# Spreading two affine rows over 128 partitions: two fp32r products of a split operand in place of one fp32 product

**Profiler page.** The page is one execution under the profiler, slowest core; times in us unless marked ns, Lnnn a source line. Parts: engine busy times, 40 slices in busy tenths (PEclk is TensorE's granted clock), DMA queues, the critical chain, the costliest instruction groups (busy, mean ns, idle before and its releaser), DMA issues.

```text
span 128.8 us, 2530 instructions
## 1 busy us (share of the span) xinstructions
PE 122.8 (95%) x966; PEld 106.7 (83%) x966; DVE 101.9 (79%) x244; ACT 67.8 (53%) x102; POOL 59.5 (46%) x79
## 2 busy tenths in 40 slices
PE   6989999999999999899999999979999999999991
PEld 6966888888788887689968768858899899999990
DVE  0059989798989799869896995998899959995631
ACT  3000476996999361596137548886654565630000
POOL 1006030018470153167239999998899890200000
DMA  4999991020000300000000000000001100112212
GB/s 136 314 375 402 419 404 66 0 66 18 0 0 0 87 3 5 0 0 5 0 0 0 0 3 5 0 0 3 5 0 41 41 30 16 41 41 81 73 54 81
DMA packets 4620, 9.06 MB, mean 70 GB/s; under 512 B 640, under 2 KB 2688, under 8 KB 4352
## 3 DMA queue, kind: packets, MB, share of 16 engines
q1 hardware_dynamic: 4608, 8.90, 19.5%
HBM read 6.80 MB, written 1.57 MB: 65 GB/s over the span
## 4 chain that ended last, share of the span: by engine, by line
PE 53%; DVE 26%; DMA 6%; POOL 6%; issue 3%; ACT 3%; SPq 2%; DVEq 0%; ACTq 0%; POOLq 0%
PE psum L431 18%; PE psum L437 7%; PE psum L559 7%; PE psum L560 6%; DMA embed<-embed_in 6%; DVE bn_stats L1012 6%; PE psum L588 4%; PE psum L473 3%; POOL bn_rstd L890 3%; DVE up_sign L1028 2%; DVE g_stats L1078 2%; DVE down_sign L1034 2%; PE psum L446 2%; POOL h L897 2%; DVE gT_lo L1092 2%
## 5 line engine op out<-in xcount | busy, mean ns | idle before, releaser
L431 PE MATMUL psum<-down_sign,gT_hi 128*128 128x256 f32 x96 | 23.6, 286 | 0.0
L431 PE MATMUL psum<-down_sign,gT_lo 128*128 128x256 f32 x96 | 23.3, 283 | 0.0
L559 PE MATMUL psum<-up_sign,x2T_hi 128*128 128x512 f32 x48 | 19.8, 413 | 0.1
L772 ACT ACTIVATE gT_hi<-psum,columns 128x512 fp32r<-128x512 f32 x24 | 15.2, 688 | 8.3 <-PE psum L437 8.3
L560 PE MATMUL psum<-up_sign,x2T_low 128*128 128x512 f32 x48 | 18.9, 393 | 0.0
L431 PEld LDWEIGHTS psum<-down_sign,gT_lo 128*128 128x128 f32 x96 | 18.4, 191 | 0.1
L431 PEld LDWEIGHTS psum<-down_sign,gT_hi 128*128 128x128 f32 x96 | 18.3, 191 | 0.1
L1092 DVE SCALAR_TENSOR_TENSOR gT_lo<-psum,columns,gT_hi 128x512 fp32r<-128x512 f32 x24 | 16.8, 740 | 1.4 <-ACT gT_hi L772 1.4
L767 ACT ACTIVATE g<-psum 128x1024 f32<-128x1024 f32 x12 | 12.3, 1026 | 6.4 <-PE psum L560 5.3
L1078 DVE BATCH_NORM_STATS2 g_stats<-g 128x6 f32<-128x512 f32 x24 | 15.2, 675 | 0.0
L740 ACT ACTIVATE act_qkv<-psum,bn_shift,bn_slope 128x512 f32<-128x512 f32 x18 | 12.8, 788 | 4.1 <-DVE bn_shift L1046 4.1
(11 more groups left out here) (99 smaller groups left out, 250.4 us busy)
## 6 DMA issues: line engine op xcount, KB each, us to landing
embed<-embed_in SPq DMA_DIRECT2D x6, 384.0 KB, 6.9
out<-h SPq DMA_DIRECT2D x12, 128.0 KB, 1.7
h<-text_in SPq DMA_DIRECT2D x2, 512.0 KB, 6.5
w_up<-w_up_in SPq DMA_DIRECT2D x1, 1024.0 KB, 9.5
w_down<-w_down_in SPq DMA_DIRECT2D x1, 1024.0 KB, 11.5
w_qkv<-w_qkv_in SPq DMA_DIRECT2D x1, 512.0 KB, 8.3
w_qkv<-w_qkv_in SPq DMA_DIRECT2D x1, 256.0 KB, 7.6
w_proj<-w_proj_in SPq DMA_DIRECT2D x1, 256.0 KB, 11.7
```

The costliest lines, as they stand in the source:

```text
L431: last = pe.matmul(dst, stationary, moving, start=(i == 0), stop=(i == len(pairs) - 1))
L559: pe.matmul(bank, x2T_hi[:, k, at], w, start=(k == 0), stop=False)
L772: act.activation(gT_hi[s % 2][:, c, :], full(("gT", c, order[s])), ACT.Copy, scale=ln_w[:, c:c + 1])\
```

**Starting point.**

| what | value |
|---|---|
| time, median of 3 runs | 130.87 us (130.64 to 131.08) |
| profiled execution | 130.61 us, of which the span of the trace is 128.8 us |
| TensorE matmuls (PE) busy | 122.8 us, 95% of the span |
| VectorE (DVE) busy | 101.9 us, 79% |
| ScalarE (ACT) busy | 67.8 us, 53% |
| GpSimd (POOL) busy | 59.5 us, 46% |
| chain that ended last | PE 53%, DVE 26%, DMA 6%, POOL 6%, issue 3%, ACT 3% |

**Computes.**

```python
def _absmean_core(W):
    gamma = jnp.mean(jnp.abs(W)) + EPS
    Ws = W / gamma
    return jnp.sign(Ws) * jnp.minimum(jnp.round(jnp.abs(Ws)), 1.0), gamma

h = jnp.einsum('btd,hd->bth', x, absmean(W_fc))     # 256 -> 1024
h = jax.nn.gelu(h, approximate=False)
h = layernorm(h, ln_w, ln_b)
return jnp.einsum('bth,dh->btd', h, absmean(W_proj))  # 1024 -> 256
```

**Patch.** ScalarE, after the preload of the gelu table, copies `row_parts` to a new fp32r tile `row_parts_hi`. VectorE, after `second_norm(2)` and ahead of `x2_lo(1)`, writes the difference of the two as fp32r to `row_parts_lo`. TensorE then spreads the rows by two fp32r products with ones that add up in the same bank, instead of one fp32 product. Two semaphores tie the new instructions, and two tiles of 4 x 512 numbers are placed in front of `rows`.

```diff
--- before.py
+++ after.py
@@ -223,6 +223,8 @@
         minus_half, _, _ = place("minus_half", [P, GROUP_TILES])
 
         row_parts, _, _ = place("row_parts", [4, 2, DIM])
+        row_parts_hi, _, _ = place("row_parts_hi", [4, 2, DIM], fp32r)
+        row_parts_lo, _, _ = place("row_parts_lo", [4, 2, DIM], fp32r)
         rows, _, _ = place("rows", [P, 2, DIM])
         row_weights, _, _ = place("row_weights", [P, HIDDEN_CHUNKS, 4], fp32r)
         norm_stats, _, _ = place("norm_stats", [P, 2, TILES, 6])
@@ -321,6 +323,7 @@
         h2_ready, h2_shifted = sem("h2_ready"), sem("h2_shifted")
         row_weight_hi_ready, row_weight_ready = sem("row_weight_hi_ready"), sem("row_weight_ready")
         row_parts_ready, rows_ready = sem("row_parts_ready"), sem("rows_ready")
+        row_parts_hi_ready, row_parts_lo_ready = sem("row_parts_hi_ready"), sem("row_parts_lo_ready")
         g_ready = sem("g_ready")
         g_stat, g_moment = sem("g_stat"), sem("g_moment")
         g_var_ready, g_rstd_ready = sem("g_var_ready"), sem("g_rstd_ready")
@@ -681,9 +684,10 @@
             transpose_x2(2)
             up_tile(0, 3)
             bank = claim(("rows",))
-            pe.wait_ge(row_parts_ready, 2)
-            pe.matmul(bank, ones[0:4, :], row_parts[:, :, :].rearrange("r a d -> r (a d)"), start=True, stop=True)\
-                .then_inc(bank_full[BANK[("rows",)]], 1)
+            pe.wait_ge(row_parts_hi_ready, 1)
+            pe.wait_ge(row_parts_lo_ready, 1)
+            matmuls(bank, [(ones[0:4, :].bitcast(fp32r), part[:, :, :].rearrange("r a d -> r (a d)"))
+                           for part in (row_parts_hi, row_parts_lo)]).then_inc(bank_full[BANK[("rows",)]], 1)
             up_tile(1, 0)
             transpose_x2(3)
             for i in range(GROUP_TILES):
@@ -823,6 +827,8 @@
             for part in range(4):
                 att_hi(1, part)
             act.preload_act_table(ACT.Gelu)
+            act.wait_ge(row_parts_ready, 2)
+            act.activation(row_parts_hi[:, :, :], row_parts[:, :, :], ACT.Copy).then_inc(row_parts_hi_ready, 1)
             x2_hi(0)
             normalise(1)
             x2_hi(1)
@@ -1213,6 +1219,9 @@
             residual(2)
             residual(3)
             second_norm(2)
+            dve.wait_ge(row_parts_hi_ready, 1)
+            dve.tensor_tensor(row_parts_lo[:, :, :], row_parts[:, :, :], row_parts_hi[:, :, :].bitcast(fp32), ALU.subtract)\
+                .then_inc(row_parts_lo_ready, 1)
             x2_lo(1)
             second_norm(3)
             residual(4)
```

**Forecast.** The prediction took TensorE to set the pace around the change, with the replaced product on the chain that ended last. 0.59 us gained and nothing paid took 130.87 to 130.28, rounded to 130.3 us, range 130.0 to 130.8.

**After the run.** The edit hardly moved the run time (-0.37%).

The changed kernel takes 130.56 us (median of 7, 129.97 to 130.71) against 130.89 us (130.64 to 131.29) for the kernel before on the same chip: ratio 0.9963, 95% interval 0.9946 to 0.9979, a gain of 0.3 to 0.7 us with 0.33 us between the medians. From there to the start of the last VectorE instruction it is 59.85 us before and 59.45 us after, 0.40 us less.

What follows compares the result with a forecast made beforehand.

Steps and rivals of the forecast that it cites:

- The fp32 product holds the chain for 1.05 us, two fp32r products cost 0.46 us, 0.59 us is given up: TensorE's spread of the rows: fp32 product 1.05 us, fp32r matmul of 512 columns 0.23 us, so 0.59 us gained.
- The chain behind the product moves with it: Behind the first up product of group 1: gelu, high part, low part and VectorE's gapless run move nearly 0.59 us earlier.
- The additions fall into idle time and cost nothing: ScalarE's copy, about 0.60 us, fits 3.12 us of idle time; VectorE's subtraction, about 0.69 us, fits 1.20 us.
- The sum: Whole kernel: 0.59 us gained and nothing paid; 130.87 less 0.59 is 130.28, rounded to 130.3 us.

**Why the prediction was nearly right in number and wrong in its path.**

The main cause: behind the spread of the affine rows, the end of the kernel is set by a grid of GpSimd additions, 0.70 us apart, on which one small VectorE instruction, which adds epsilon to four gelu variances, has to wait. The change moved TensorE's work 0.39 us ahead and, as a side effect, that grid 0.33 us back; together 0.72 us, about one whole step, so that this instruction ended with the addition ahead of the old one. The gain is one step of the grid less its shift, 0.70 - 0.33 = 0.37 us (130.89 to 130.56 us measured). Six traces, in us from the start of ScalarE's normalisation of tile pair 1, which lies ahead of the subtraction and the products (of the change, only ScalarE's copy runs before it, in idle time):

| kernel | GpSimd's additions begin | the small instruction begins | ends | last VectorE instruction begins |
|---|---|---|---|---|
| before | 14.13 | 17.34 | 17.67 | 59.85 |
| changed | 14.46 | 16.95 | 17.31 | 59.45 |
| only the added copy and subtraction | 14.46 | 17.33 | 17.99 | 60.14 |
| only two fp32r products, both of the same operand, the low part left out | 14.09 | 16.94 | 17.63 | 59.79 |
| changed, operands of 128 rows | 14.47 | 16.51 | 17.30 | 59.47 |
| changed, waits ahead of the last up tile | 14.46 | 16.94 | 17.31 | 59.48 |

In all six the small instruction ends within 0.03 us of the end of an addition. With the copy and the subtraction alone it arrives as before, finds the grid 0.33 us later, and the kernel loses (131.31 us, ratio 1.0024, 1.0006 to 1.0042). With the products alone it arrives 0.40 us earlier, but 0.02 us after the end of the addition that it would have had to catch; it takes 0.69 us, ends with the same addition as before, and the kernel gains nothing (130.86 us, ratio 0.9996, 0.9975 to 1.0017). With that instruction done by GpSimd instead, behind its additions, the kernel before gains about the 0.33 us that the instruction took there (ratio 0.9978, 0.9958 to 0.9997, which is 0.29 us), and the products alone then show their gain on top (0.9944, 0.9922 to 0.9966): their trace ends 0.42 us ahead of the other's, where it was 0.06 us with the instruction on VectorE. That settles the cause.

Point by point:

- "The fp32 product holds the chain for 1.05 us, two fp32r products cost 0.46 us, 0.59 us is given up": right in direction, mis-sized. They hold it for 0.66 us, and 0.39 us is given up. The price of 0.23 us was read off a matmul of 128 rows among others of 128 rows. Here, beside matmuls of 128 rows, the first product of 4 rows has its weights loaded only when it starts, and so has the first matmul behind, and the steps are 0.32 to 0.34 us. With the same two products widened to 128 rows the stretch from the last up matmul ahead to the first behind fell from 0.98 to 0.70 us, three steps of 0.23 us; with the semaphore waits moved away from the product it stayed at 0.98 us. How much of the fp32 product's 1.05 us goes to the same loads was not measured.
- "The chain behind the product moves with it": this step failed. It moves up to the small instruction that adds epsilon to four gelu variances, and there the time is rounded up to the end of a GpSimd addition. The chain of the kernel before showed that instruction with 0.33 us, where others of its kind take 0.17 us; that was passed over as a part of VectorE's dense run. Idle time does not show such a wait, because it stands inside the instruction's duration.
- "The additions fall into idle time and cost nothing": right for the two engines that got them, which kept 2.48 and 0.61 us of idle time (the table load, which the prediction put inside ScalarE's 3.12 us of idle time, ended where that idle time began); wrong for the kernel. VectorE's subtraction of 0.67 us ran beside a reciprocal root of GpSimd, which took 1.06 us in each of the four kernels with the subtraction and 0.70 us in the four without. GpSimd had no gap afterwards to make that up before its additions. The kernel before shows this price already, in rows that were passed over: another subtraction of two SBUF tensors there runs beside a reciprocal root of GpSimd, which takes 0.93 us, where the five others of its kind take 0.55 to 0.56 us.

```profile
29.25 0.68 DVE L992 TENSOR_TENSOR w_qkv_lo<-w_qkv,w_qkv_hi 128x512 fp32r<-128x512 f32 x1
29.41 0.93 POOL L890 TENSOR_TENSOR bn_rstd<-bn_var,minus_half 128x1 f32<-128x1 f32 x1 [1.67 <-DVE bn_var L1022]
```

- The sum, 0.59 us, gave 130.3 us, and 130.56 us was measured. It came out this near because two errors met: the smaller product gain and the later grid made up one step. That is luck. Either part alone came out above the forecast range of 130.0 to 130.8 us (130.86 and 131.31 us). That the gain is over 0.3%, as forecast with a chance of 0.63, is likely and not certain: it is 0.37%, with an interval of 0.21 to 0.54%.

The Trainium skill gives a reason why the two engines hold each other up, in Advanced Engine Details and Errata, section VectorE Performance Modes: VectorE's second port to SBUF is shared with GpSimd, and GpSimd's instructions and VectorE's two-port ones block each other. The Trainium skill's page VectorE: DVE Perf Modes, section "Mode 2×_2P — use both read ports for one tensor", adds that a scalar operation from SBUF to SBUF can use both ports where its outermost dimension is even, as four is here, and that one on two tensors has its second port busy with the second tensor. With that rule the traces agree in three places: the scalar operation on four variances waited beside GpSimd's additions (0.33 to 0.79 us in place of 0.17), the subtraction of two SBUF tensors delayed GpSimd (1.06 in place of 0.70 us), and the low parts, which read one operand from PSUM, kept their duration beside GpSimd (0.74 us). In a fourth they do not: the scalar operation on two variances, in the kernel before, took its usual 0.17 us in the middle of GpSimd's normalisation of a tile.

```profile
68.42 2.43 POOL L885 TENSOR_SCALAR xn<-h,norm_moments,norm_rstd 128x256 f32<-128x256 f32 x2
...
70.33 0.17 DVE L980 TENSOR_SCALAR norm_var<-norm_moments 128x2 f32<-128x2 f32 x1
```

So the wait on the additions is shown, and that the port is its reason was only argued; no run here isolated it.

**What to carry to other kernels.**

Compare a small instruction's duration with that of its like elsewhere in the same trace: an addition to four numbers that takes twice or four times as long is probably waiting for another engine, and a gain ahead of it may be rounded away or doubled. When work is put into an idle gap, look at what the other engines do at that time, not only at the engine with the gap, and look in the same trace for a place where the same two kinds of instruction already run side by side: the price may stand there. A change whose parts each gain nothing can gain together, and the other way round, so a sum of parts needs the trace of each.

**What the runs showed of the hardware.**

- VectorE's scalar operation from SBUF to SBUF on 4 elements takes 0.17 us where GpSimd is idle. Beside GpSimd's additions of 256 columns it took 0.33 to 0.79 us and ended 0.03 us behind the end of one of them, 14 times of 14 in eight traces. Once it began 0.08 us before the end of an addition, and ended only with the next.
- Not every such operation waits. On 1 element it took 0.15 us inside a GpSimd addition of 256 columns, in eight traces of eight; on 2 elements it took 0.46 to 0.50 us beside such an addition and ended with it, but 0.17 us (four traces) or 0.23 us (the four with the subtraction) beside GpSimd's normalisation of a tile. What decides it is open.
- VectorE's subtraction of two SBUF tensors (0.67 us) stretched a GpSimd power on 2 elements from 0.70 to 1.06 us, and another (0.68 us) a GpSimd power on 1 element from 0.55 to 0.93 us, the latter in all eight traces.
- Matmuls of 512 columns with 4 rows between ones with 128 rows take steps of 0.32 to 0.34 us, and 0.22 to 0.24 us with 128 rows throughout, at a granted clock of 1.0 (2.4 GHz) in both.
